# Attention by transposed scores with seeded score banks, in a cross-attention and expert kernel

### What is the reference?

```python
y = layernorm(x); kv = concat([ctx, y], axis=1)               # 1536 keys
q = rms_norm(split_heads(y @ Wq, 32), q_norm_w)               # 32 heads of 128
k = rms_norm(split_heads(kv @ Wk, 8), k_norm_w); v = split_heads(kv @ Wv, 8)
p = softmax((q @ k.T) / sqrt(128))                            # 4 query heads share one k, v
x = x + concat_heads(p @ v) @ Wo
y = layernorm(x); scores = y @ Wr.T                           # 64 experts of rank 16
g = scatter(softmax(top16(scores)))
x = x + 2 * ((y @ A) * g) @ B
```

### What does the change do?

Projections: keys of a tile of 128 are stored as the difference to the tile four places earlier (the first four tiles of a batch's head as they are); keys, values and queries are stored already split into hi and lo halves (twice the bytes), with both norm weights in the queries. Attention: scores are made transposed (128 keys x 512 queries). Ahead of them a product of the hi halves alone gives untransposed scores, and VectorE takes their maxima. Each of four score banks is seeded by a product of ones and a diagonal of minus the maxima; then key differences accumulate in it, so that each of its three tiles becomes the next. ScalarE takes the exponential twice (float32 and fp32r), GpSimd the low half, VectorE adds the probabilities up, and two products with ones sum them over the partitions. The row sums go through DRAM (four small DMAs) to the reciprocal and back as a row broadcast to all partitions. The diff, cut to its core:

```diff
 # projections, VectorE, per key unit
+    if t >= LAG_D:                                   # LAG_D = 4
+        nc.vector.tensor_tensor(kn[:, (u - LAG_D) % RING, :], kn[:, u % RING, :],
+                                kn[:, (u - LAG_D) % RING, :], ALU.subtract).then_inc(s_delta, 1)
 # ScalarE and VectorE, per stored unit: e_hi, e_lo in place of ev; two stores in place of one
+    act.dma_start(dst_hi, e_hi[:, o % 2, :]...); act.dma_start(dst_lo, e_lo[:, o % 2, :]...)
 # attention
-    LAG_E, LAG_T, LAG_V = 3, BLK + 2, BLK + 4
-    LAG_RB = BLK + 6
-    LAG_O = LAG_V + BLK - 1
+    LAG_M = 12
+    LAG_S = LAG_M + 15
+    LAG_V = LAG_S + 3
+    LAG_SUM = LAG_S + 16
+    LAG_RI = LAG_S + 21
+    LAG_ON = LAG_S + 25
+    LAG_OLO = LAG_S + 27
+    LAG_WO = LAG_S + 28
 # TensorE, in one slot
-    split_matmul(nc, ps_s[:, s % RB, :], q_hi[:, n % 2, qs], q_lo[:, n % 2, qs],
-                 k_hi[:, b, ks], k_lo[:, b, ks], True, True).then_inc(s_score, 1)
...
-    for i in range(QT):
-        last = nc.tensor.transpose(ps_p[:, j % 2, i * P:(i + 1) * P],
-                                   pr[:, n % 2, i, j * P:(j + 1) * P], ident[:, :])
+    n = at(k, s, LAG_SUM)
+    if n is not None:
+        pe.wait_ge(s_rslo, heads(k, n))
+        nc.tensor.matmul(ps_m[:, :], ones[:, :], rs_hi[:, :], start=True, stop=False)
+        nc.tensor.matmul(ps_m[:, :], ones[:, :], rs_lo[:, :], start=False, stop=True).then_inc(s_sum, 1)
+    y = s - LAG_S
+    if exists(k, y):
+        bank = ps_s[:, j % SB, :]                    # SB = 4
+        pe.wait_ge(s_exp, tiles(k, y - SB))
+        if j < SB:
+            nc.tensor.matmul(bank, ones[:, :], diag[:, :, :]..., start=True, stop=False)
+        nc.tensor.matmul(bank, k_hi[:, b, ks], q_hi[:, r, :], start=False, stop=False)
+        nc.tensor.matmul(bank, k_hi[:, b, ks], q_lo[:, r, :], start=False, stop=False)
+        nc.tensor.matmul(bank, k_lo[:, b, ks], q_hi[:, r, :], start=False, stop=True).then_inc(s_score, 1)
+    y = s - LAG_M
+    if exists(k, y):
+        i, c = 2 * (e // 6) + e % 2, e % 6 // 2
+        pe.wait_ge(s_max, tiles(k, y - 2))
+        nc.tensor.matmul(ps_x[:, i % 2, :], q_hi[:, r, i * P:(i + 1) * P],
+                         k_hi[:, b, c * CW:(c + 1) * CW], start=c == 0, stop=True).then_inc(s_mx, 1)
+    y = s - LAG_V
+    if exists(k, y):
+        if j == 0:
+            pe.wait_ge(s_oraw, heads(k, n - 1))
+        pe.wait_ge(s_plo, tiles(k, y))
         split_matmul(nc, ps_o[:, :], v_hi[:, b, j, :], v_lo[:, b, j, :],
                      pt_hi[:, y % 4, :], pt_lo[:, y % 3, :], ...).then_inc(s_pv, 1)
 # ScalarE, in one slot
-    nc.scalar.activation(pr[...], ps_s[:, y % RB, :], ACT.Exp, bias=nm[:, n % 2, i:i + 1], accum_out=rs[...])
...
-    nc.scalar.activation(pt_hi[:, j % 2, :], ps_p[:, j % 2, :], ACT.Copy).then_inc(s_phi, 1)
+    n = at(k, s, LAG_V + KT)
+    if n is not None:
+        act.wait_ge(s_pv, tiles(k, n * KT + KT - 1))
+        nc.scalar.activation(oraw, ps_o[:, :], ACT.Copy).then_inc(s_oraw, 1)
+    y = s - LAG_S
+    if exists(k, y):
+        act.wait_ge(s_score, tiles(k, y))
+        act.wait_ge(s_plo, tiles(k, y - 2 * BLK))
+        act.wait_ge(s_blk, blocks(k, y // BLK - 2))
+        nc.scalar.activation(pr[:, y // BLK % 2, 1 + y % BLK, :], ps_s[:, j % SB, :], ACT.Exp)
+        act.wait_ge(s_pv, tiles(k, y - 4))
+        nc.scalar.activation(pt_hi[:, y % 4, :], ps_s[:, j % SB, :], ACT.Exp).then_inc(s_exp, 1)
...                                                   # rs_hi, lrow, o_hi: one 512-wide copy each per head
 # GpSimd, in one slot (beside the splitting of the output weights, its splitting of k, q, v is gone)
+    nc.gpsimd.tensor_tensor(pt_lo[:, y % 3, :], pr[:, y // BLK % 2, 1 + y % BLK, :],
+                            pt_hi[:, y % 4, :].bitcast(F32), ALU.subtract).then_inc(s_plo, 1)
...                                                   # on = oraw * rb, once per head
 # VectorE, in one slot
-    nc.vector.tensor_tensor(pt_lo[:, j % 2, :], ps_p[:, j % 2, :], pt_hi[:, j % 2, :]..., ALU.subtract)
+    y = s - LAG_S - 1
+    if exists(k, y) and y % BLK == BLK - 1:           # BLK = 4: every fourth slot
+        dst = rsum[:, :] if nth == 2 else pr[:, 1 - here, 0, :]
+        terms = pr[:, here, (0 if nth else 1):, :].rearrange("p n q -> p q n")
+        nc.vector.tensor_reduce(dst, terms, AX.X, ALU.add).then_inc(s_blk, 1)
...                                                   # rs_lo, ri, o_lo, the maximum, nm, diag
 # SyncE, per head: lrow -> DRAM -> lq (128x4), then ri -> DRAM -> rb (a row broadcast to 128 partitions)
```

More of the change, by code:

```diff
@@ L52, in split_matmul, with projections @@
     return nc.tensor.matmul(out, w_lo, x_hi, start=False, stop=stop)
-def projections(nc, x, ctx_t, w_kvq, q_norm, k_norm, ident, pre, s_pre, s_st, s_vst, k_s, v_s, q_s):
+def projections(nc, x, ctx_t, w_kvq, q_norm, k_norm, ident, xt, arena_a, arena_b, loads, s_st, kd_s, v_s, q_s):
     NKV = KVH // HPC
@@ L181, in _ @@
                                  w_view[:, p * WROWS:(p + 1) * WROWS, bass.ds(j * (2 * CW) + (2 * NKV + c) * CW, CW)])
+            sp.wait_ge(s_unit, NB * UNITS + K_UNITS + V_UNITS)
             for h in range(2):
[L185 to L188, removed]
+                sp.wait_ge(s_st[h], 16 * OUTS + 32)
+            loads.key(sp, 0, 0)
+            for n in range(GRP):
+                loads.query(sp, 0, n)
+            loads.value(sp, 0, 0)
         @block.gpsimd
@@ L568, in spread_vector, with __init__, sem, key @@
                                          self.y_hi[:, rows, cols].bitcast(F32), ALU.subtract).then_inc(self.s_xlo, 1)
-def attention(nc, stores, k_s, v_s, q_s, wo, x, wr_t, acc, ident, stage, s_stage, kq, norm, s_wr):
-    BLK = QT * (SK // CW)
+class Loads:
+    def __init__(self, nc, ctx, arena_a, arena_b, kd_s, v_s, q_s):
+        def sem(name):
+            return ctx.enter_context(nc.semaphore(name))
+        n_kd = NB * SK
+        self.k_hi = arena_a[:, 0:n_kd].rearrange("p (b t) -> p b t", b=NB)
+        self.k_lo = arena_a[:, n_kd:2 * n_kd].rearrange("p (b t) -> p b t", b=NB)
+        self.q_hi = arena_a[:, 2 * n_kd:].rearrange("p (n t) -> p n t", n=GRP)
+        self.v_hi = arena_b[:, 0:n_kd].rearrange("p (b t d) -> p b t d", b=NB, t=KT)
+        self.v_lo = arena_b[:, n_kd:2 * n_kd].rearrange("p (b t d) -> p b t d", b=NB, t=KT)
+        self.q_lo = arena_b[:, 2 * n_kd:].rearrange("p (n t) -> p n t", n=GRP)
+        self.kd_s, self.v_s, self.q_s = kd_s, v_s, q_s
+        self.s_k = [sem("l_k0"), sem("l_k1")]
+        self.s_v = [sem("l_v0"), sem("l_v1")]
+        self.s_q = [sem(f"l_q{n}") for n in range(GRP)]
+    def key(self, eng, g, b):
+        for dst, src in zip((self.k_hi, self.k_lo), self.kd_s):
+            eng.dma_start(dst[:, b, :].bitcast(F32), src[bass.ds(g, 1), b, :, :].rearrange("o d t -> d (o t)"))\
+                .then_inc(self.s_k[b], 16)
+    def value(self, eng, g, b):
+        for dst, src in zip((self.v_hi, self.v_lo), self.v_s):
+            eng.dma_start(dst[:, b, :, :].rearrange("p t d -> p (t d)").bitcast(F32),
+                          src[bass.ds(g, 1), b, :, :, :].rearrange("o p t d -> p (o t d)")).then_inc(self.s_v[b], 16)
+    def query(self, eng, g, n):
+        for dst, src in zip((self.q_hi, self.q_lo), self.q_s):
+            eng.dma_start(dst[:, n % GRP, :].bitcast(F32),
+                          src[bass.ds(g * GRP + n % GRP, 1), n // GRP, :, :].rearrange("o d t -> d (o t)"))\
+                .then_inc(self.s_q[n % GRP], 16)
@@ L581, in attention @@
+def attention(nc, stores, loads, wo, x, wr_t, acc, ident, stage, hgw, l_s, r_s, norm, s_wr):
     NBLK = SK // CW
-    BODY = NB * GRP * BLK
     HB = NB * GRP
-    TILES = HB * QT
-    LAG_E, LAG_T, LAG_V = 3, BLK + 2, BLK + 4
-    LAG_RB = BLK + 6
-    LAG_O = LAG_V + BLK - 1
-    RB = 4
+    BODY = HB * KT
+    SB = 4
+    BLK = 4
+    LAG_M = 12
[6 more added lines that the diff above has]
+    LAG_WO = LAG_S + 28
@@ L661, in attention, with exists, tiles @@
-        WO_FIRST = [s for s, (b, u) in WO_SLOTS.items() if u == 0]
-        WO_ALL = NB * N_WO
-        W0 = min(s for s, (b, u) in WO_SLOTS.items() if b == 1)
-        NORM_AT = {W0 - 2: 0, W0: 1, W0 + 2: 2, W0 + 4: 3}
-        SPREAD_AT = {W0 + 1: 0, W0 + 3: 1, W0 + 4: 2, W0 + 6: 3}
-        x_banks = ps_s[:, 0:2, :]
-        LOADED = 2
-        SHARED = 3
+        def exists(k, y):
+            return not (isinstance(k, int) and (k == 0 and y < 0 or k == KVH and y >= 0))
+        def tiles(k, y):
+            return k * BODY + (BODY + y + 1)
@@ new lines, in heads, with blocks, units, at @@
+        def heads(k, n):
+            return k * HB + (HB + n + 1)
+        def blocks(k, m):
+            return k * (3 * HB) + (3 * HB + m + 1)
+        def units(k, v):
+            return k * (NB * N_WO) + (NB * N_WO + v + 1)
+        def at(k, s, lag):
+            y = s - lag
+            return y // KT if y % KT == 0 and exists(k, y) else None
+        WO_SLOTS = {}
+        for b in range(NB):
```

(180 more changed lines are left out.)

632 lines of the change are left out of this document (297 added, 335 removed).

### What did one profiled run look like?

One profiled execution on the slowest core, in us unless ns is written; L12 is line 12 of the kernel. 1 busy time (PEld: TensorE's weight loads), 2 busy tenths in 40 slices (PEclk: granted clock), 3 DMA queues, 4 the chain that ended last, 5 costly groups with the idle time before them and its releaser, 6 DMA issues. The chain is left out here.

```text
span 3008.8 us, 43231 instructions
## 1 busy us (share of the span) xinstructions
PE 2943.3 (98%) x14720; PEld 2419.5 (80%) x14720; DVE 1606.8 (53%) x2886; ACT 1290.0 (43%) x2924; POOL 787.5 (26%) x394
## 2 busy tenths in 40 slices
PE   7999998999998999999999999999999999999999
PEld 6888887888887788888888888888888888887777
DVE  5300334410233767667667667667667667666552
ACT  3211222211123657556556557556556556555210
POOL 4112555310552403203203203203203202200411
PEclk9999999999999999999999999999999999999999
DMA  5222444321443301101001101101101101100311
GB/s 192 74 81 74 134 135 145 116 80 46 126 140 97 113 18 50 36 15 51 32 18 51 32 18 47 36 18 44 39 18 43 40 18 43 40 8 1 114 61 49
DMA packets 160424, 187.79 MB, mean 62 GB/s; under 512 B 7616, under 2 KB 114112, under 8 KB 160192
## 3 DMA queue, kind: packets, MB, share of 16 engines
q1 hardware_dynamic: 72080, 134.49, 13.8%
q10 hardware_dynamic: 88112, 50.34, 5.6%
HBM read 138.68 MB, written 46.14 MB: 61 GB/s over the span
## 5 line engine op out<-in xcount | busy, mean ns | idle before, releaser
L906 ACT ACTIVATE pt_hi<-ps_p 128x512 fp32r<-128x512 f32 x768 | 460.1, 599 | 708.8 <-PE ps_p L805 705.9
L960 DVE TENSOR_TENSOR pt_lo<-ps_p,pt_hi 128x512 fp32r<-128x512 f32 x768 | 529.8, 690 | 364.3 <-ACT pt_hi L906 363.3
L951 DVE TENSOR_REDUCE mx<-ps_s 128x1 f32<-128x512 f32 x768 | 524.0, 683 | 19.4 <-PE ps_s L52 14.4
L885 ACT ACTIVATE pr<-ps_s,nm 128x512 f32<-128x512 f32 x768 | 524.3, 683 | 19.8 <-issue 12.9
L50 PE MATMUL ps_u<-w_hi,kv_hi 128*128 128x512 f32 x1280 | 510.8, 399 | 21.3 <-DVE kv_lo L428 13.0
L52 PE MATMUL ps_u<-w_hi,kv_lo 128*128 128x512 f32 x1280 | 501.0, 391 | 0.0
L51 PE MATMUL ps_u<-w_lo,kv_hi 128*128 128x512 f32 x1280 | 500.2, 391 | 0.0
L805 PEld LDWEIGHTS ps_p<-ident,pr 128*128 128x128 f32 x3072 | 382.3, 140 | 105.2 <-issue 0.6
L805 PE MATMUL ps_p<-ident,pr 128*128 128x128 f32 x3072 | 461.0, 272 | 0.0
L435 DVE TENSOR_REDUCE ss<-sq 128x4 f32<-128x512 f32 x112 | 77.0, 687 | 599.5 <-ACT sq L346 599.5
L50 PE MATMUL ps_s<-kq 128*128 128x512 f32 x768 | 356.5, 464 | 19.5 <-POOL kq L738 10.9
(11 more groups left out here) (143 smaller groups left out, 4114.8 us busy)
## 6 DMA issues: line engine op xcount, KB each, us to landing
stage_a<-in_w_kvq SPq DMA_DIRECT2D x48, 1024.0 KB, 5.5
q_s<-ev ACTq DMA_DIRECT2D x64, 256.0 KB, 2.3
stage_b<-q_s SPq DMA_DIRECT2D x64, 256.0 KB, 2.6
stage_b<-in_wo SPq DMA_DIRECT2D x32, 512.0 KB, 3.5
k_s<-ev ACTq DMA_DIRECT2D x48, 256.0 KB, 2.3
v_s<-vev ACTq DMA_DIRECT2D x48, 256.0 KB, 2.3
stage_b<-k_s SPq DMA_DIRECT2D x16, 768.0 KB, 4.4
stage_b<-v_s SPq DMA_DIRECT2D x16, 768.0 KB, 4.2
```

The costliest lines, as they stand in the source:

```text
L885: nc.scalar.activation(pr[:, n % 2, i, c * CW:(c + 1) * CW], ps_s[:, y % RB, :], ACT.Exp, bias=nm[:, n % 2, i:i + 1], accum_out=rs[:, n % ...
L906: nc.scalar.activation(pt_hi[:, j % 2, :], ps_p[:, j % 2, :], ACT.Copy).then_inc(s_phi, 1)
L951: nc.vector.reduce_max(mx[:, n % 2, i, c:c + 1], ps_s[:, s % RB, :], AX.X).then_inc(s_max, 1)
L960: nc.vector.tensor_tensor(pt_lo[:, j % 2, :], ps_p[:, j % 2, :], pt_hi[:, j % 2, :].bitcast(F32), ALU.subtract).then_inc(s_plo, 1)
```

### How long did it take before?

| | before |
|---|---|
| median of 3 runs | 3004.56 us (3004.04 to 3011.23) |
| profiled execution, span | 3008.8 us |
| TensorE (PE) busy | 2943.3 us, 98%, 14720 matmuls |
| VectorE (DVE) busy | 1606.8 us, 53% |
| ScalarE (ACT) busy | 1290.0 us, 43% |
| GpSimd (POOL) busy | 787.5 us, 26% |
| DMA | 187.79 MB, mean 62 GB/s |

### What happened to the run time?

The kernel now needs 10.0% more time.

| | before | after |
|---|---|---|
| median | 3004.53 us (4 runs) | 3307.82 us (4 runs), ratio 1.0998 (1.0983 to 1.1014) |
| profiled execution, span | 3008.8 us | 3305.5 us |
| TensorE busy | 2943.3 us, 98%, 14720 matmuls | 2959.9 us, 90%, 12544 matmuls |
| VectorE busy | 1606.8 us, 53% | 2169.3 us, 66% |
| ScalarE busy | 1290.0 us, 43% | 1209.5 us, 37% |

A forecast was written before the change was run, and what follows sets the result against it. The prediction took TensorE to bound attention: 3005 us, less 126 for fewer products, plus 25 for both ends and 51 for waits, gave 2955 us, range 2905 to 3020.

The forecast's parts named there:

- 14 tiles of sums at the same rate: VectorE per head in attention: sums of probabilities cost per tile what the maxima cost, 683 ns.
- with small work near 20 us of 26: VectorE per head: maxima, sums and small work together take near 20 us of the head's 26.
- The allowance of 0.8 us a head for waits: Attention: TensorE waits on long reductions before a maximum, the single output bank and GpSimd; 51 us in all.
- a fuller stretch without a price of its own: GpSimd in attention: twelve subtractions at 1.29 us beside weight splitting, counted only within the 0.8 us a head.
- The gain counted from TensorE's products, 126 us: Attention with output projection: a pass falls from 227 to 212 us of TensorE, 126 us less over eight passes.
- The ends, put at 25 us: Longer pipeline and larger loads before the first score, plus the exposed row-sum chain after the last head: 25 us added.
- The longer pipeline ahead of the first output: Start of attention: pipeline before the first score grows to 27 slots with larger loads, within the 25 us.
- the added subtractions and doubled stores hide under it: Projections: TensorE's work stays the same and covers the extra subtractions and stores, so no time is added.
- The strongest way to a slower kernel: Attention: in-order engines wait on one another, 2.5 us a head, giving about 3065 us; slower overall given 0.21.

### Why was the prediction wrong?

The forecast was 2955 us (2905 to 3020); measured were 3307.82 us. The main cause of the outcome is VectorE's sums of the probabilities, which read with a step of one tile. They take 13.45 us of each head and bring VectorE's work to 26.6 us a head, as much as TensorE's own 26.4, and TensorE stands waiting for the maxima that queue behind them: 31.69 us a head against 27.95 before. With the sums reading the same number of values in memory order (a change of nothing else but which values are added) they took 2.27 and 2.81 us instead of 3.87 and 4.79, and the kernel took 3113 us instead of 3308: 195 of the 303 us lost.

Point by point:

- **The step that failed: "14 tiles of sums at the same rate" as the maxima, "with small work near 20 us of 26" on VectorE.** The maxima were right at 682 ns. The sums were not at the same rate: the maxima read neighbouring values, the sums read one value from each of four or five tiles for every result. By the groups of the profile after, VectorE's work per head is 13.45 us of sums (9.6 priced, 7.9 in memory order), 8.2 of maxima and 5.0 of smaller work (the output's low half 1.63, diagonal and row sums 0.83 and 0.82, output adds 1.37, two tiny ones): 26.6 us. The smaller work was mis-sized too: the forecast of 20 us leaves 2.2 us for it. TensorE needs 114 products x 0.232 = 26.4 us a head. Here, with equal work and two banks between them, the two in-order engines did not hide each other: TensorE stood 186 us for maxima. VectorE could not spread its work over the whole head either: 257 us of its idle time lie ahead of the adds of the output projection, while TensorE makes those products. The profile before holds no large reduction with a step, so the rate was carried over from another pattern. The Trainium skill, page "SBUF — State Buffer", section "Door 1: The DMA port swizzle", says that consecutive accesses to one 16-byte line run at full rate and each access that crosses to a new line pays; the factor of 1.70 between the two orders agrees with it, though only one step was tried here and the line's length is not shown.
- **The allowance of 0.8 us a head for waits** came out at 31.69 - 26.4 = 5.3 us a head over the bare products, 334 us over 63 heads. The waits of TensorE that the profile lists in that stretch add up to 245 us, 180 of them for maxima. The granted clock there was 0.97, against 1.00 before, for which the forecast had no term; 3% of 1996.5 us is some 60 us, an estimate of what the lower clock level added. With both limits cut (sums in memory order, GpSimd's low half over 64 of 512 columns) the clock was 1.00 and a head took 27.31 - 26.4 = 0.9 us more than its products, as allowed.
- **GpSimd, named as a fuller stretch without a price of its own,** is the second limit. With the sums in memory order, shortening its low half took the kernel from 3113 to 3027 us; with the sums as they are, from 3308 to 3241 us. Late low halves and weight pieces make the scaled output late, ScalarE waits for it ahead of the copy of the output bank, and TensorE waits for the copy: 97 us in all in a kernel whose sums covered only 8 of 512 columns, 3 us at a time in two of eight heads and about 1 us in most others. After one long wait of 2.97 us TensorE's products start 0.43 us apart for about 3.4 us, the lower clock level of 1.2 GHz, before they return to 0.23 (2.4 GHz); the granted clock was 0.79 over the 8 us around it. Eight products at 0.43 in place of 0.23 us add 1.5 us, half of the wait itself.
- **The gain counted from TensorE's products, 126 us,** was too large by itself. It set 227 us a pass, from the matmuls of a window that was not a whole number of passes, against a bare 212. By heads, a pass before takes 8 x 27.95 = 223.6 us, so the work taken out (the transposes, less the products added) is worth about 8 x 12 = 96 us, and with the waits that stay at most 48 us over 63 heads was seen, in the kernel with sums over 8 columns and the short low half.
- **The ends, put at 25 us,** cost 60, and not where they were sought. The longer pipeline ahead of the first output cost nothing: that output comes 31.5 us later, but the last transposes of the projections already start 31.0 us later (996.3 against 965.3). So "the added subtractions and doubled stores hide under it" failed as well. New there are TensorE's waits for the key differences (13.3 us); the rest was not taken apart. At the far end the part from the last output to the experts is 28.6 us longer. The last output is scaled 27.2 us after its copy (3040.7 to 3067.9), where one operation did both before. That chain is not the four small DMAs alone: the second one landed 1.6 us after its issue at 3046.48, but the reciprocal of what it brought starts at 3060.70, with steps of the next normalisation ahead of it in VectorE's list. So 12.6 us went by there.
- **The strongest way to a slower kernel** was put as engines waiting on one another at 2.5 us a head, 3065 us. The direction was right, the main mechanism not: with the sums moved behind the maxima in VectorE's list the kernel still took 3331 us, so this order was not the cost, while the amount of VectorE's work was worth 195 us. The second limit, GpSimd holding up ScalarE and ScalarE holding up TensorE, is of the kind named.

Even with both limits cut, in kernels that leave out part of the work, the time was 3019 to 3027 us, not under the 3005 us of before: the 40 to 48 us won in the heads do not pay for the 60 us lost at the ends.

### What carries over to other kernels?

When work moves off the engine that bounds a kernel, price it on the receiving engine by a row with the same access pattern: here a sum over tiles cost 1.70 times one in memory order, which was 195 of the 303 us lost. An engine planned near the bounding engine's time (here 20 of 26 us a head, then 26.6), with one or two buffers between, is to be priced as a second bound, and so is the next engine in line. And compare stages over whole periods (output to output), as the rate of a window that cuts a period was off here by 4 us in 224.

### What did the runs show of the hardware?

- A VectorE reduction of 2048 float32 values per partition to 512 sums took 3.87 us with a step of 2048 bytes between the terms and 2.27 us in memory order; of 2560 values, 4.79 and 2.81 us. GpSimd at work beside it made no difference to it (3.88 us with GpSimd's load cut).
- A VectorE subtraction of two 128x512 tiles from SBUF took 1.63 us beside a busy GpSimd and 0.79 us with GpSimd's load cut. The Trainium skill, page "SBUF — State Buffer", section "SBUF: two separate sides", says that a VectorE operation with two SBUF inputs and a GpSimd operation that reads SBUF take the shared port in turn, each for its whole length; both observations agree with it, the first because the sums have one input.
- After a wait of 2.97 us TensorE went on at its lower clock level: 0.23 us between products before the wait, 0.43 us from under 1 us after it, for about 3.4 us. Waits of this length came in two of eight heads there. Over the 63 heads the granted clock was 0.97 in the change, with 245 us of waits, and 1.00 in the kernel with both limits cut, with 56 us.
